# A new order of TensorE's attention work, with the division by the softmax sums moved out of the units

### What is the reference?

```python
qkv = x @ w_qkv                                  # S = 1024 tokens, D = 128
q, k, v = (to_heads(q), to_heads(k), to_heads(v))
scores = jnp.einsum('bhqd,bhkd->bhqk', q, k) / jnp.sqrt(jnp.float32(hd))
causal = jnp.tril(jnp.ones((s, s), bool))
scores = jnp.where(causal, scores, jnp.finfo(scores.dtype).min)
attn = jax.nn.softmax(scores, axis=-1)
o = jnp.einsum('bhqk,bhkd->bhqd', attn, v)
o = o.transpose(0, 2, 1, 3).reshape(b, s, d) @ w_o
```

### What was edited?

The fixed rounds are replaced by a written list, STEP, of all items of a group in TensorE's order (the first number says whether an item belongs to the next group, 1, this one, 0, or the one before, -1). Every PV stands alone, with S or ST items between it and the next one; full-width and short S units alternate in another order; the order of ST and PV (QUEUE) is the same but for the items between them. OT's PSUM is now emptied by a plain copy on ScalarE into `sums`, and once for each batch element VectorE takes the reciprocals of all sums and GpSimd multiplies ("NO"). Since both ScalarE and VectorE empty units now, there is one semaphore for each of the two units.

```diff
-        q = (r - 6) // 2
-        out += [(n, "PV", *QUEUE[q]), (n, "PV", *QUEUE[q + 1])]
...
+STEP = [
+    (1, "S", (0, 0), 0), (0, "ST", (0, 0), 0), (1, "S", (1, 0), 1), (0, "ST", (0, 0), 1), (1, "S", (4, 0), 1),
+    (-1, "PV", 1, 3), (1, "S", (4, 1), 0), (0, "ST", (0, 1), 0), (1, "S", (1, 0), 0), (-1, "PV", 1, 7),
+    (1, "S", (0, 0), 1), (-1, "CP", 1, 0), (0, "ST", (0, 1), 1), (1, "S", (6, 1), 1), (1, "S", (6, 0), 0),
+    (0, "ST", (0, 2), 0), (0, "PV", 0, 0), (0, "ST", (0, 2), 1), (0, "MT", 1, 0), (0, "ST", (0, 3), 0),
+    (1, "S", (2, 0), 0), (0, "ST", (0, 3), 1), (1, "S", (7, 0), 0), (0, "ST", (1, 0), 0), (0, "PV", 0, 1),
+    (1, "S", (2, 0), 1), (0, "ST", (1, 0), 1), (0, "PV", 0, 2), (1, "S", (4, 0), 0), (0, "ST", (1, 4), 0),
+    (0, "PV", 0, 3), (1, "S", (5, 1), 1), (0, "ST", (1, 4), 1), (0, "V1", 0, 0), (-1, "OT", 0, 0), (1, "S", (5, 1), 0),
+    (0, "CP", 0, 0), (0, "ST", (1, 1), 0), (-1, "OT", 1, 0), (0, "ST", (1, 1), 1), (1, "S", (7, 0), 1),
+    (0, "P0", 0, 0), (0, "V0", 0, 0), (1, "S", (6, 1), 0), (0, "ST", (1, 5), 0), (0, "PV", 1, 0), (1, "S", (3, 0), 1),
+    (0, "ST", (1, 5), 1), (1, "S", (3, 0), 0), (0, "ST", (1, 2), 0), (0, "P1", 0, 0), (0, "ST", (1, 2), 1),
+    (1, "S", (6, 0), 1), (0, "PV", 1, 4), (0, "P2", 0, 0), (0, "ST", (1, 6), 0), (1, "S", (7, 1), 0), (0, "PV", 1, 1),
+    (1, "S", (5, 0), 1), (0, "ST", (1, 6), 1), (1, "S", (5, 0), 0), (0, "ST", (1, 3), 0), (0, "PV", 1, 5),
+    (1, "S", (7, 1), 1), (0, "ST", (1, 3), 1), (0, "PV", 1, 2), (0, "ST", (1, 7), 0), (0, "P3", 0, 0), (1, "MT", 0, 0),
+    (0, "ST", (1, 7), 1), (1, "S", (4, 1), 1), (0, "PV", 1, 6),
+]
...
         for r in range(ROUNDS):
...
+            elif 0 <= n + d < GROUPS:
+                order.append((n + d, kind, x, y))
+                if kind == "OT" and (x, (n + d) % NG) == (1, NG - 1):
+                    order.append((n + d, "NO", 0, 0))
...
+            def emptied(eng, du):
+
+                eng.wait_ge(unit_done[du % 2], du // 2 + 1)
...
                         if it.du is not None and it.du >= 2:
-                            pe.wait_ge(unit_done, it.du - 1)
+                            emptied(pe, it.du - 2)
...
+                            nc.scalar.activation(sums[:, 4 * it.x:4 * it.x + 4, G4 * g:G4 * g + G4, :], turned[:, :, :, 0:VW1],
+                                                 ACT.Copy).then_inc(unit_done[it.du % 2], 1)
...
+                        if it.kind == "NO":
+                            b = it.n // NG
+                            emptied(dve, SUMS_UNIT[it.n, 1])
+                            nc.vector.reciprocal(rs[:, :, :], sums[:, :, :, HD]).then_inc(inverse, 1)
...
-                            nc.vector.reciprocal(rs[:, it.x, :, :], turned[:, :, :, HD])
-                            dve.drain()
...
-                                rs[:, it.x, :, :].rearrange("p t (h a) -> p t h a", a=1).to_broadcast([P, 4, G4, HD]),
-                                ALU.mult).then_inc(unit_done, 1)
...
+                            pool.wait_ge(inverse, b + 1)
+                            nc.gpsimd.tensor_tensor(
+                                o[:, b * TB:(b + 1) * TB, :].rearrange("p t (h c) -> p t h c", h=H), sums[:, :, :, 0:HD],
+                                rs[:, :, :].rearrange("p t (h a) -> p t h a", a=1).to_broadcast([P, TB, H, HD]),
+                                ALU.mult).then_inc(normed, 1)
```

More of the change, by code:

```diff
@@ L53 @@
 GROUPS = B * NG
-ROUNDS = 24
 def scores(i, x):
@@ L69, in width_of @@
     return c0, BANK * (half + 1) - c0
[L73 to L77, removed]
+STEP = [
[14 rows of a table added]
+]
+QUEUE = [x for _, kind, x, y in STEP if kind == "ST" and y]
+FINAL = {half: [x for x in QUEUE if x[0] == half][-1] for half in range(2)}
+FIRST_MAXIMA = [(x, y) for _, kind, x, y in STEP if kind == "S"][0]
+LAST_MAXIMA = [(x, y) for _, kind, x, y in STEP if kind == "S"][-1]
+LAST_LOW = [(x, y) for _, kind, x, y in STEP if kind == "S" and x[0] < 4][-1]
 PRODUCTS = len(QUEUE)
-assert PRODUCTS % SLOTS == 0
+assert PRODUCTS % SLOTS == 0 and QUEUE[0] == (0, 0) and QUEUE[4] == (1, 0)
 PROJECTIONS = [("P", qk, c) for qk in range(2) for c in range(2)]
@@ L122, in schedule @@
     order += [(n, "L", 0, 0) for n in range(3)]
[L123 to L127, removed]
+    for d, kind, x, y in STEP:
+        if kind in ("S", "MT") and d == 1:
+            order.append((0, kind, x, y))
+    for n in range(GROUPS + 1):
+        g, more = n % NG, n < GROUPS - NG
         if n + 3 < GROUPS:
             order.append((n + 3, "L", 0, 0))
[L130 to L136, removed]
+        for d, kind, x, y in STEP:
+            if kind[0] == "P" and kind != "PV":
+                if g == 1 and more:
+                    order.append((n, "P", *divmod(int(kind[1]), 2)))
+            elif kind == "V0":
+                if g == 2 and more:
+                    order.append((n // NG + 1, "V", 0, 0))
+            elif kind == "V1":
+                if g == 0 and n < GROUPS:
+                    order.append((n // NG, "V", 1, 0))
+                    if more:
+                        order.append((n // NG + 1, "X", 0, 0))
+            elif 0 <= n + d < GROUPS:
+                order.append((n + d, kind, x, y))
+                if kind == "OT" and (x, (n + d) % NG) == (1, NG - 1):
+                    order.append((n + d, "NO", 0, 0))
     items, du, eu = [], 0, 0
@@ L147 @@
 MAXIMA_UNIT = {(it.n, it.x): it.du for it in SCHEDULE if it.kind == "MT"}
+LOW_UNIT = {it.n: it.du for it in SCHEDULE if it.kind == "S" and (it.x, it.y) == LAST_LOW}
+SUMS_UNIT = {(it.n, it.x): it.du for it in SCHEDULE if it.kind == "OT"}
 EXP_BANK = {(it.n, it.x): it.eu for it in SCHEDULE if it.kind == "ST" and it.y == 1}
@@ L345, in attention_of @@
             ot = own("ot", [P, 2, BANK])
-            rs = own("rs", [P, 2, 4, G4])
-            unit_full, unit_done = sem(f"{tag}_unit_full"), sem(f"{tag}_unit_done")
+            sums = own("sums", [P, TB, H, VW1])
+            rs = own("rs", [P, TB, H])
+            unit_full = sem(f"{tag}_unit_full")
+            unit_done = [sem(f"{tag}_unit_done{i}") for i in range(2)]
+            inverse, normed = sem(f"{tag}_inverse"), sem(f"{tag}_normed")
             bank_full, bank_done = sem(f"{tag}_bank_full"), sem(f"{tag}_bank_done")
@@ L410, in _ @@
                             kk0, kk1 = scores(i, x)
-                            if (it.x, it.y) == MAXIMA[0]:
+                            if (it.x, it.y) == FIRST_MAXIMA:
                                 pe.wait_ge(strips[g], LOAD * (n // NG + 1))
@@ L420, in _ @@
                             if it.x == 0:
-                                pe.wait_ge(unit_done, it.du - 4)
+                                emptied(pe, LOW_UNIT[n])
                             else:
@@ L438, in _ @@
                             if j == 0 and it.y == 0:
-                                pe.wait_ge(unit_done, MAXIMA_UNIT[n, half] + 1)
+                                emptied(pe, MAXIMA_UNIT[n, half])
                             for a in range(2):
@@ L495, in _ @@
                             nc.scalar.activation(ot[:, it.x, :], bank(SUM_BANK), ACT.Copy).then_inc(sum_out, 1)
+                        elif it.kind == "OT":
+                            b, g = divmod(n, NG)
+                            act.wait_ge(unit_full, it.du + 1)
+                            if b and (g, it.x) == (0, 0):
+                                act.wait_ge(normed, b)
+                            at = unit_at(it)
+                            turned = ps[:, at:at + BANK].rearrange("p (t h c) -> p t h c", t=4, h=G4)
+                            nc.scalar.activation(sums[:, 4 * it.x:4 * it.x + 4, G4 * g:G4 * g + G4, :], turned[:, :, :, 0:VW1],
+                                                 ACT.Copy).then_inc(unit_done[it.du % 2], 1)
                 @block.vector
@@ L504, in _ @@
                     for it in SCHEDULE:
-                        if it.du is None:
+                        if it.kind == "NO":
+                            b = it.n // NG
+                            emptied(dve, SUMS_UNIT[it.n, 1])
+                            nc.vector.reciprocal(rs[:, :, :], sums[:, :, :, HD]).then_inc(inverse, 1)
+                        if it.du is None or it.kind == "OT":
                             continue
@@ L522, in _ @@
                                         1.0, NEG, ALU.add, ALU.max, dst)
-                                last.then_inc(unit_done, 1)
+                                last.then_inc(unit_done[it.du % 2], 1)
                             else:
@@ L526, in _ @@
                                 nc.vector.tensor_reduce(partial[:, i - 4, x, 2 * it.y:2 * it.y + 2], both, AX.X,
-                                                        ALU.max).then_inc(unit_done, 1)
+                                                        ALU.max).then_inc(unit_done[it.du % 2], 1)
                             if (it.x, it.y) == LAST_MAXIMA:
@@ L538, in _ @@
```

(12 more changed lines are left out.)

### What does the profiler show before the change?

One profiled execution on the slowest core, in us unless ns is written; L12 is line 12 of the kernel. 1 busy time (PEld: TensorE's weight loads), 2 busy tenths in 40 slices (PEclk: granted clock), 3 DMA queues, 4 the chain that ended last, 5 costly groups with the idle time before them and its releaser, 6 DMA issues. The chain is left out here.

```text
span 2685.6 us, 39376 instructions
## 1 busy us (share of the span) xinstructions
PE 2313.9 (86%) x13282; PEld 1299.0 (48%) x13282; DVE 1519.2 (57%) x4741; ACT 1376.2 (51%) x2591; POOL 448.4 (17%) x679
## 2 busy tenths in 40 slices
PE   2789898989899899999944589889989879999997
PEld 1333333333367667666732233333333347777775
DVE  4666767566224787778886576666666422232332
ACT  2265656555445566656622165555655545555453
POOL 1021212111100222211222121221211110000000
PEclk9577868675689999999976587776776679999998
DMA  3211111210100000000000211121110020000001
GB/s 73 48 19 24 21 29 21 33 16 1 37 27 1 1 1 1 2 1 1 1 0 4 44 26 27 21 34 22 23 24 3 1 63 1 1 0 0 0 0 32
DMA packets 35849, 46.07 MB, mean 17 GB/s; under 512 B 7330, under 2 KB 26324, under 8 KB 35668
## 3 DMA queue, kind: packets, MB, share of 16 engines
q1 hardware_dynamic: 34448, 43.09, 8.6%
q10 hardware_dynamic: 1220, 0.68, 0.1%
HBM read 12.29 MB, written 2.10 MB: 5 GB/s over the span
## 5 line engine op out<-in xcount | busy, mean ns | idle before, releaser
L491 ACT ACTIVATE f_pt<-ps 128x512 f32<-128x512 f32 (+3 forms) x1536 | 654.2, 496 | 601.4 <-PE ps L444 595.3
L520 DVE CUSTOM_DVE_ANT_0 f_junk<-ps,sb_mask 128x512 bf16<-128x512 f32 (+3 forms) x1024 | 450.2, 486 | 373.0 <-PE ps L415 368.3
L444 PE MATMUL ps<-f_qt,f_ka 32*128 32x512 f32 (+3 forms) x1536 | 550.2, 530 | 46.9 <-ACT f_pt L491 43.4
L415 PE MATMUL ps<-f_ka,f_qs 32*128 32x512 f32 (+3 forms) x1536 | 376.4, 520 | 132.6 <-DMA f_ka<-f_raw 39.8
L902 PE MATMUL ps<-f_w,f_experts_h 128*128 128x128 f32 x4096 | 489.9, 279 | 0.0
L902 PEld LDWEIGHTS ps<-f_w,f_experts_h 128*128 128x128 f32 x4096 | 479.7, 195 | 17.5 <-issue 13.2
L918 ACT ACTIVATE f_experts_h<-ps,sb_fcols 128x512 f32<-128x512 f32 x512 | 334.3, 687 | 267.9 <-PE ps L816 264.3
L816 PE MATMUL ps<-sb_ft,f_w 128*128 (+1 forms) x1024 | 465.8, 600 | 4.7 <-ACT f_experts_h L918 2.5
L458 PE MATMUL ps<-f_pt,f_va 128*9 128x512 f32 (+3 forms) x3072 | 437.6, 707 | 0.0
L415 PEld LDWEIGHTS ps<-f_ka,f_qs 32*128 32x128 f32 x1536 | 168.6, 226 | 429.1 <-issue 137.7
L1143 DVE SCALAR_TENSOR_TENSOR f_experts_acc<-ps,f_experts_shares,f_experts_acc 128x128 f32<-128x128 f32 x512 | 144.0, 343 | 386.1 <-PE ps L902 386.1
(11 more groups left out here) (135 smaller groups left out, 1844.4 us busy)
## 6 DMA issues: line engine op xcount, KB each, us to landing
f_qs<-f_hi SPq DMA_DIRECT2D x256, 32.0 KB
f_ka<-f_hi SPq DMA_DIRECT2D x256, 32.0 KB
f_w<-in_L_ffn_w SPq DMA_DIRECT2D x32, 256.0 KB, 5.5
f_xt<-sb_ft SPq DMA_DIRECT2D x8, 512.0 KB, 2.9
f_qs<-f_raw SPq DMA_DIRECT2D x128, 32.0 KB
f_ka<-f_raw SPq DMA_DIRECT2D x128, 32.0 KB
sb_x<-in_L_attn_q_x SPq DMA_DIRECT2D x4, 512.0 KB, 7.5
out_dram<-sb_x SPq DMA_DIRECT2D x1, 2048.0 KB, 8.7
```

The lines of the kernel that those rows point to most:

```text
L415: last = nc.tensor.matmul(ps[:, c0:c0 + kk1 - kk0], qs[strip(h), g, i * P:(i + 1) * P], ka[strip(h), g, kk0:kk1], start=True, stop=True)
L444: nc.tensor.matmul(bank(bank_at(it, a), width), ka[strip(h), g, j * P:(j + 1) * P], qt[strip(h), n % 2, c0:c0 + width], start=True, stop=T ...
L491: nc.scalar.activation(pt[:, slot(n, it.x), head_of(it, a), 0:width], bank(bank_at(it, a), width), ACT.Exp, scale=SCALE).then_inc(bank_don ...
L520: last = nc.vector.tensor_tensor_reduce(junk[:, it.du % 2, a, 0:width], ps[:, at + a * BANK:at + a * BANK + width], mask[:, BANK - width:B ...
```

### How fast was the old version?

| | before |
|---|---|
| time, median of 3 | 2684.07 us (2681.5 to 2702.95) |
| the profiled execution: its time / its span | 2687.36 us / 2685.6 us |
| mean granted clock of TensorE, share of full | 0.816 |
| TensorE (PE) busy | 2313.9 us, 86% |
| VectorE (DVE) busy | 1519.2 us, 57% |
| ScalarE (ACT) busy | 1376.2 us, 51% |
| GpSimd (POOL) busy | 448.4 us, 17% |

### What did the forecast say?

It took TensorE, paced by its clock, to bound attention; +124 us for a lower clock and -65 for removed waits, about +60 on the path that sets the end, gave 2745 us, range 2560 to 2850.

### Faster or slower?

Change in run time: -10.9%.

The kernel after takes 2397.08 us in the median of four runs (2382.47 to 2404.31) against 2687.01 us before, the median with a fourth run. The ratio is 0.8906 (95% interval 0.8849 to 0.8963): about 290 us, or 11%, faster.

The account below looks back on a forecast made before the run.

Parts of the forecast that it names:

- The step that failed: Attention stages: splitting double PV blocks makes clock rises rarer, mean clock falls to about 0.58; 1270 us become 1394, +124 us.
- The first half: Attention stages: the clock rises behind double blocks of PV; single PVs at the low clock make rises rarer.
- the term for the clock: Attention stages: a lower mean clock, 0.58 instead of 0.715, costs +124 us.
- The rival that the prediction named: Attention: evenly spread PVs hold the clock up, at 0.85; -102 us, ending near 2520; faster by over 1% had chance 0.38.
- neither half of the prediction: Attention: one side slower, +124 us for the clock and -65 for waits; the other faster, evenly spread PVs, near 2520 us.
- the sum: Attention stages: +124 us for the clock and -65 for removed waits, about +60 us on the path that sets the end.
- The price of the clock: Attention stages: 0.43 of VectorE time per us for each unit of clock, from rates 0.731 and 0.601; 0.664 at 0.715.
- The removed waits: Attention stages: half of TensorE's 139 us idle time returns, about -65 us.
- The division: Attention stages: VectorE loses the divisions, part of the removed waits; no size of its own.

### Why was the prediction wrong?

The prediction was 2745 us, slower, where the kernel takes 2397.

**The main cause.** TensorE's clock stays at full through nearly all of attention. The same 13282 matmuls are busy 215.6 us less (2313.9 to 2098.3), three quarters of the 290 us; the other 74.4 us are waits that are gone. The cause of both is the new order of the items: with the order alone, and the division left on VectorE, the kernel took 2374.3 us; with the division moved alone, 2698.4 us.

**The step that failed** was this: the clock rises behind double blocks of PV, the change splits these, so rises become rarer and the mean clock in attention falls from 0.71 to about 0.58, which costs +124 us. The first half has a true core: with the PVs put singly into the old order the clock rose 12 times between 160 and 640 us, where it had risen 26 times, and once stayed at 0.50 for 136 us. The error was to count rises and not falls. In the kernel before the clock fell 26 times between 160 and 640 us. In the kernel after it fell once between 130 and 540 us, for 3 us, so what was once gained stayed. The clock in attention went to 0.96 and 0.92, and TensorE's busy time changed by -216 us where the term for the clock was +124.

**What stood ahead of the falls.** In the 3 us ahead of the 26 falls of the kernel before (a length chosen here just to look) TensorE was busy 2.29 us on average, of which PV 0.24: S and ST, with waits between them. That PV was scarce there is not the common point. With single PVs and the maxima in the old order PV had 0.83 us of the 3 ahead of a fall, and TensorE was busy 2.31; with PVs in pairs it was busy 1.98, PV 0.20. And the kernel after has ten stretches of 4.4 to 6.1 us without PV between 246 and 543 us, at the full clock throughout: from 350.1 to 356.0 us TensorE was busy 5.69 of 5.90 us with S, ST, OT and projections. What the kernels with many falls share is that TensorE waits more while the clock is at full. Here is the first attention stage, from its first PV to its last:

| kernel | time of the stage, us | of it at the full clock, us | TensorE busy in that part | TensorE busy at 0.50 |
|---|---|---|---|---|
| before | 620.0 | 266.3 | 83% | 96% |
| after | 467.9 | 426.7 | 94% | 97% |
| after, PVs in pairs | 689.6 | 191.4 | 74% | 94% |
| before, PVs singly | 620.0 | 232.1 | 88% | 95% |
| after, maxima in the old order | 649.2 | 197.1 | 88% | 97% |
| before, with matmuls added | 646.3 | 488.5 | 92% | 97% |

In the old order TensorE waits for 17% of the time at the full clock and for 4% at 0.50; in the new one it waits for 5.5% and 3%. The two kernels in which it waits least at the full clock, the one after and the one with matmuls added, are those that keep it. It is not the waits alone: the kernel before waits more there than the two at 88% and is still longer at full, as its double blocks of PV bring the clock back more often (26 times between 160 and 640 us, against 12 with single PVs and 15 with the old maxima). That the waits let the clock fall is read from this table and from the rows ahead of the falls; no run changed the waits alone.

**The rival that the prediction named**, that evenly spread PVs hold the clock up since no stretch is without them, gave the right direction and half of the reason. Stretches without PV remain, as above, and spread PVs alone hold nothing up. It was sized at 2520 us with a clock of 0.85; the clock came out at 0.96 and 0.92.

**What neither half of the prediction saw** is that the order of the maxima matters too; it had no term in the sum. Put singly into the old order, the PVs left the time at 2698.8 us. With all of the new order but the maxima as before (those of the first four query tiles together, then those of the later ones), the kernel took 2733.5 us, and with all of it but PVs in pairs 2815.5 us. So both are needed. In the kernel with the old maxima S waited 42.9 us for VectorE's maxima of the first four query tiles, in the kernel before 26.1 and in the kernel after 8.1 us. A masked maximum over 128 keys takes VectorE 0.285 us and one over 512 keys 0.686 us, and such a unit needs two, so mixing narrow and wide units leaves it time to empty one before TensorE needs it. That last sentence is argued from the waits, not isolated any further.

**The price of the clock** was sized too small as well. The prediction drew a line through two windows, at clocks of 0.87 and 0.57, and got 0.43 us of VectorE's work per us for each unit of clock, and 0.664 at the mean clock of the stages; the stages themselves give 391.11 / 650 = 0.602 and 386.01 / 620 = 0.623. Split by the clock, the first stage of the kernel before passes 214.70 us of VectorE's work in 266.28 us at full and 164.80 in 353.70 at 0.50, or 0.806 and 0.466: 0.68 per unit of clock.

**The removed waits** were sized at -65 us. From the first PV to the last of the two stages TensorE's idle time fell from 123.8 to 47.4 us, or by 76.4, and over the whole span by 74.4. That term was right in sign and somewhat small.

**The division** was expected to help a little by freeing VectorE. It did not: alone it made the kernel 0.9% slower (ratio 1.0086, 1.0046 to 1.0125).

**The clock by itself** was tested by adding 768 matmuls of full height to the kernel before. They took 427.3 us of TensorE, the span grew by 70, and the three lines of attention matmuls took 1157.4 us instead of 1364.2, as much as after the change (1158.3). The clock in attention rose to 0.88. This shows that the shorter busy time does not need the new order, only a clock that is held up. The whole kernel was slower all the same (2751.0 us, ratio 1.024), so that the clock alone would make the old order faster is not shown.

The Trainium skill, "TensorE: Matmul & The Clock Gate", in its section "HAM oscillation — how this bites in real kernels", explains an oscillating clock by dense stretches between gaps of 3 to 5 us in which TensorE waits for a load. The trace here is of another kind: from 150 to 640 us of the kernel before, no matmul waited longer than 1.1 us, and the clock fell all the same. What that page states in "What's actually happening", that the clock has two states, 1.2 and 2.4 GHz, and that activity lifts it from the lower one, agrees with the windows at 0.50 and 1.00 and with the 3 us ahead of the rises, in which TensorE was busy 2.98 us.

### What carries over to other kernels?

Where TensorE's mean granted clock lies between the two levels, read its falls and rises one by one, and ask for each what ran in the stretch ahead of it and how much TensorE waited there; the falls can matter more than the rises. Look at TensorE's busy share in the stretches at the full clock by themselves: the average over both levels hides the waits (90% before and 95% after in the first stage, where at the full clock it is 83% and 94%). Compare the busy time of identical matmuls before and after: it tells time of the clock from time of waits without a model. And an order is one thing: each half of this one, alone, gave nothing or lost, so a failed trial of one half says little about the whole.

### What did the runs show of the hardware?

The clock fell to 1.2 GHz while TensorE was busy three quarters of the time (2.29 of the 3 us ahead of a fall in the kernel before), with no wait above 1.1 us. Work without PV kept the clock in one kernel and did not raise it in another. With S, ST, OT and projections and no PV, the kernel after kept the full clock from 350.1 to 356.0 us, busy 5.69 of 5.90 us. With the same kinds of items the kernel with the maxima in the old order was busy for all of 9.60 us, from 532.0 to 541.6, and its clock stayed at 0.50. In the 3 us ahead of the rises of the kernel before, PV had 2.51 us. A matmul of 128 rows and 512 columns in the rounded fp32 type, added to the kernel before, was followed by the next matmul 0.43 us later at the full clock, and not 0.21 us, the least that had been reckoned for it, as these rows of its timeline show (300.17 - 299.74):

```profile
299.74 0.50 PE L413 MATMUL ps<-f_ka 128*128 128x512 f32 x1
300.17 0.50 PE L416 MATMUL ps<-f_ka,f_qs 32*128 32x512 f32 x2
```
